# Five early transposes moved from transfers to TensorE, with the weight loads and the LN2 chain reordered

## The diff under test

Five more transposes go over TensorE: q and k of chunks 0 and 1, and LN1 of chunk 4. They use the same two PSUM tiles (kva, kvb) and the same pair of copies as the LN1 transposes; the state in those tiles is zeroed after the last of them, inside `outputs(0)`. The three groups of transfers leave the SyncE queue. `wo` is loaded right behind `wv`; the four slices of `wf` wait for the k transposes of chunks 2, 3, 4 and 5; the loads of x for chunks 3 and 4 move up by one or more weight slices. In the loop the LN2 transpose of chunk i - 6 is issued ahead of the q and k transposes of chunk i. At the end, ScalarE and VectorE take parts of the LN2 chain and of the last scores in another order. Below is the diff, cut to its core.

```diff
...
-            return 16 * ((c - 4) // 2 + 1)
+            return 16 * ((c - 5) // 2 + 1)
+        def slotq(c):
+            return 16 * (c // 2)
+        T_LN = {0: 0, 1: 1, 2: 2, 3: 3, 4: 6}
+        T_Q = {0: 4, 1: 7}
+        T_K = {0: 5, 1: 8}
...
+            def transpose(n, src):
+                if n >= 2:
+                    pe.wait_ge(a_T, n)
+                    pe.wait_ge(v_T, n)
+                for half, dst in enumerate((bank(4), bank(5)) if n == 1 else (kva, kvb)):
+                    for j in range(4):
+                        k = 4 * half + j
+                        m = pe.matmul(dst[:, j * 128:j * 128 + 128], src[:, k * 128:k * 128 + 128],
+                                      ident[:], start=True, stop=True, skip_group_check=True)
+                    m.then_inc(p_T, 1)
             def ln_transpose(c):
                 pe.wait_ge(a_ln1, c + 1)
-                if c >= 2:
-                    pe.wait_ge(a_T, c)
-                    pe.wait_ge(v_T, c)
-                for half, dst in enumerate((bank(4), bank(5)) if c == 1 else (kva, kvb)):
-                    for j in range(4):
-                        k = 4 * half + j
-                        m = pe.matmul(dst[:, j * 128:j * 128 + 128],
-                                      ln1[c % 2][:, k * 128:k * 128 + 128], ident[:],
-                                      start=True, stop=True, skip_group_check=True)
-                    m.then_inc(p_T, 1)
+                transpose(T_LN[c], ln1[c % 2])
+            def q_transpose(c):
+                pe.wait_ge(v_phi, c + 1)
+                transpose(T_Q[c], phi[c % 2][:, 0:D])
+            def k_transpose(c):
+                pe.wait_ge(v_phi, c + 1)
+                transpose(T_K[c], phi[c % 2][:, D:2 * D])
             def first_slice(w, name, a, chunks, done):
...
-                pe.wait_ge(d_qT[c % 2], slot(c))
-                pe.wait_ge(d_kT[c % 2], slot(c))
+                if c < 2:
+                    pe.wait_ge(a_T, T_K[c] + 1)
+                    pe.wait_ge(v_T, T_K[c] + 1)
+                else:
+                    pe.wait_ge(d_qT[c % 2], slotq(c))
...
                                       va[:, h * 65:h * 65 + 65],
                                       start=False, stop=(j == 3), skip_group_check=True)
                 m.then_inc(p_Y, 1)
+                if c == 0:
+                    pe.wait_ge(v_init, 1)
+                    pe.wait_ge(a_T, 9)
+                    pe.wait_ge(v_T, 9)
+                    pe.matmul(kva[:, 0:455], zero[:, 0:128], zero[:, 0:455], start=True,
+                              stop=False, skip_group_check=True)
+                    pe.matmul(kvb[:, 0:65], zero[:, 0:128], zero[:, 0:65], start=True,
+                              stop=False, skip_group_check=True)
                 if c < N - 1:
                     pe.wait_ge(v_phi, c + 1)
                     for a in range(8):
...
-            for a in range(WS):
+            for a in (0, 1, 2):
                 first_slice(wv, "wv", a, (0, 1, 2), p_v)
-            pe.wait_ge(a_T, P0 + 1)
-            pe.wait_ge(v_T, P0 + 1)
+            q_transpose(0)
+            first_slice(wv, "wv", 3, (0, 1, 2), p_v)
+            k_transpose(0)
             for half in range(2):
                 pe.wait_ge(a_v, half + 1)
                 proj_half(half, ln1T[3], wq, half, p_q)
+            ln_transpose(4)
             for half in range(2):
                 pe.wait_ge(a_v, half + 3)
                 proj_half(2 + half, ln1T[3], wk, half, p_k)
-            pe.wait_ge(v_init, 1)
-            pe.matmul(kva[:, 0:455], zero[:, 0:128], zero[:, 0:455], start=True, stop=False,
-                      skip_group_check=True)
-            pe.matmul(kvb[:, 0:65], zero[:, 0:128], zero[:, 0:65], start=True, stop=False,
-                      skip_group_check=True)
+            q_transpose(1)
             pe.wait_ge(a_q, 8)
             pe.wait_ge(a_k, 8)
             scores(0)
             for half in range(2):
                 pe.wait_ge(a_v, half + 5)
                 proj_half(4 + half, ln1T[3], wv, half, p_v)
+            k_transpose(1)
             pe.wait_ge(a_v, 8)
             outputs(0)
-            pe.wait_ge(d_1T[0], slot1(4))
+            pe.wait_ge(a_T, T_LN[4] + 1)
+            pe.wait_ge(v_T, T_LN[4] + 1)
             for half in range(2):
                 proj_half(half, ln1T[0], wq, half, p_q)
...
                 if has(c - 2):
                     ve.wait_ge(p_kv, c - 1)
-                    ve.wait_ge(d_qT[c % 2], slot(c - 2))
-                    ve.wait_ge(d_kT[c % 2], slot(c - 2))
+                    if c < 4:
+                        ve.wait_ge(p_T, 2 * (T_K[c - 2] + 1))
+                    else:
+                        ve.wait_ge(d_qT[c % 2], slotq(c - 2))
+                        ve.wait_ge(d_kT[c % 2], slotq(c - 2))
                 ve.tensor_tensor(out=phi[c % 2][:], in0=rot[:], in1=qk[c % 3][:],
...
-            ln_evict(0)
-            ln_evict(1)
+            t_evict(0, ln1T[0])
+            t_evict(1, ln1T[1])
             ln_stats(2, -1)
-            ln_evict(2)
+            t_evict(2, ln1T[2])
             ln_stats(3, -1)
             rope(0)
-            ln_evict(3)
+            t_evict(3, ln1T[3])
+            ln_stats(4, -1)
             feature(0)
-            rope(1)
-            ln_stats(4, -1)
+            rope_products(1)
+            t_evict(4, qT[0])
+            rope_parts(1)
+            t_evict(5, kT[0])
             feature(1)
-            rope(2)
+            t_evict(6, ln1T[0])
+            rope_products(2)
+            t_evict(7, qT[1])
+            rope_parts(2)
             causal(0)
-            ln_stats(5, -1)
+            t_evict(8, kT[1])
             divide(0)
             feature(2)
+            ln_stats(5, -1)
             rope_products(3)
             causal(1)
             rope_parts(3)
...
             residual1(N - 4)
+            causal(N - 1)
             ln_stats(N + 3, N - 4)
-            causal(N - 1)
             residual2(N - 6)
             divide(N - 1)
             residual2(N - 5)
...
             def ln_first(c):
                 ac.wait_ge(v_nmr, c + 1)
-                if 2 <= c < 6:
-                    ac.wait_ge(p_T, 2 * (c - 1))
-                elif c >= 6:
+                if 2 <= c < 7:
+                    ac.wait_ge(p_T, 2 * (T_LN[c - 2] + 1))
...
-            ln_evict(0)
-            ln_evict(1)
+            t_evict(0, ln1T[0])
+            t_evict(1, ln1T[1])
             ln_rstd(2, -1)
             ln_first(2)
-            ln_evict(2)
+            t_evict(2, ln1T[2])
             for c in range(P0):
                 evict_q(c, 2 * c)
             ln_rstd(3, -1)
             ln_first(3)
             for c in range(P0):
                 evict_k(c, 2 * c)
-            ln_evict(3)
+            t_evict(3, ln1T[3])
             exponent(0)
-            for c in range(P0):
-                evict_v(c, 2 * c)
-            exponent(1)
             ln_rstd(4, -1)
             ln_first(4)
+            t_evict(4, qT[0])
+            evict_v(0, 0)
+            evict_v(1, 2)
+            t_evict(5, kT[0])
+            evict_v(2, 4)
+            exponent(1)
             evict_q(3, 0)
+            t_evict(6, ln1T[0])
             evict_k(3, 2)
+            t_evict(7, qT[1])
             evict_A(0)
             evict_v(3, 4)
-            ln_rstd(5, -1)
+            t_evict(8, kT[1])
             exponent(2)
-            ln_first(5)
             state(1)
             evict_q(4, 0)
+            ln_rstd(5, -1)
             evict_A(1)
+            ln_first(5)
             evict_v(4, 4)
...
                 evict_v(i, 4)
+                if i == N - 1:
+                    ln_second(i - 6)
                 evict_A(i - 1)
                 exponent(i)
-                ln_second(i - 6)
+                if i < N - 1:
+                    ln_second(i - 6)
                 if i == I0:
                     for a in range(WS):
...
             for c in (N - 6, N - 5):
                 ln_rstd(c + 7, c)
                 ln_second(c)
+            evict_A(N - 1)
             ln_rstd(N + 3, N - 4)
-            evict_A(N - 1)
             ln_second(N - 4)
             for c in (N - 3, N - 2, N - 1):
...
             load_w(wq, wq_d, "wq", 3)
             load_w(wk, wk_d, "wk", 0)
+            load_x(3)
             load_w(wk, wk_d, "wk", 1)
-            load_x(3)
             load_w(wk, wk_d, "wk", 2)
             load_w(wk, wk_d, "wk", 3)
             load_w(wv, wv_d, "wv", 0)
+            load_x(4)
             load_w(wv, wv_d, "wv", 1)
             load_w(wv, wv_d, "wv", 2)
             load_w(wv, wv_d, "wv", 3)
-            load_x(4)
             load_x(5)
-            gp.wait_ge(p_v, 6)
-            load_w(wo, wo_d, "wo", 0)
+            for a in range(WS):
+                load_w(wo, wo_d, "wo", a)
+            load_r(0)
             load_x(6)
-            gp.wait_ge(p_k, 8)
-            load_w(wo, wo_d, "wo", 1)
-            gp.wait_ge(p_v, 8)
```

(44 more changed lines are left out.)

## What the kernel has to compute

```python
x = x + attn(layernorm(x))         # below
x = x + layernorm(x) @ sign(Wf).T

def attn(x):
    q, k, v = x @ Wq.T, x @ Wk.T, x @ Wv.T       # split into 16 heads
    q, k = elu(rope(q)) + 1, elu(rope(k)) + 1
    # per head, over the tokens t in order:
    #   K_sum += k_t ;  KV += outer(k_t, v_t)
    #   y_t = (q_t @ KV) / max(q_t @ K_sum, 1e-6)
    return Y @ Wo.T
```

## Where the time went without the edit

| | |
|---|---|
| time, median of 3 runs | 724.02 us (722.32 to 724.94) |
| profiled execution: its own time, span of its slowest core (core 0) | 728.16 us, 726.6 us |
| spans of the 8 cores in it | 705.8 (core 3) to 726.6 us |
| core 0, busy share of the span: TensorE, VectorE, ScalarE, GpSimd | 88%, 64%, 49%, 9% |
| core 0, TensorE busy in 65 to 80 us, 80 to 90 us, 110 to 120 us, 120 to 140 us | 5.13, 5.37, 3.15, 8.67 us |
| core 0, granted TensorE clock in the same stretches (1.00 is 2.4 GHz) | 0.75, 0.52, 0.84, 0.65 |
| core 0, 160 to 680 us: TensorE busy, granted clock | 505.79 of 520 us, 0.99 |
| core 0, 680 to 727 us: TensorE busy, granted clock | 30.67 of 47 us, 0.90 |

### Profiler output for the unedited kernel

The page is one execution under the profiler, slowest core; times in us unless marked ns, Lnnn a source line. Parts: engine busy times, 40 slices in busy tenths (PEclk is TensorE's granted clock), DMA queues, the critical chain, the costliest instruction groups (busy, mean ns, idle before and its releaser), DMA issues.

```text
span 726.6 us, 13664 instructions; the slowest of 8 cores (705.8 to 726.6 us)
## 1 busy us (share of the span) xinstructions
PE 639.6 (88%) x4626; PEld 302.9 (42%) x4626; DVE 465.8 (64%) x691; ACT 353.8 (49%) x566; POOL 63.1 (9%) x115
## 2 busy tenths in 40 slices
PE   3888372789999999999999999999999999987782
PEld 1333141344444444444444444444444444433331
DVE  4166262386777777777777777777777777773451
ACT  3237161369555555555555555555555555541120
POOL 5001020100000000000000000000000000000000
PEclk9999597799999999999999999999999999997997
DMA  8999999754777789566885669977889955554432
GB/s 171 176 188 126 161 162 109 158 112 79 161 160 160 111 153 181 128 148 148 148 129 153 156 150 160 160 160 160 124 143 158 176 130 130 115 108 98 102 72 87
DMA packets 184500, 101.90 MB, mean 140 GB/s; under 512 B 167024, under 2 KB 167280, under 8 KB 184432
## 3 DMA queue, kind: packets, MB, share of 16 engines
q1 hardware_dynamic: 165888, 42.82, 43.2%
q0 software_dynamic: 18544, 58.20, 32.7%
HBM read 53.81 MB, written 16.78 MB: 97 GB/s over the span
## 4 chain that ended last, share of the span: by engine, by line
PE 74%; DMA 13%; DVE 5%; issue 2%; ACT 2%; SPq 2%; POOL 1%; DVEq 0%; ACTq 0%; POOLq 0%
PE R L156 67%; DMA wv<-wvT 6%; DMA kT<-phi 3%; DMA lnAT<-lnA 3%; PE R L207 2%; PE R L234 2%; PE R L226 1%; PE kva L244 1%; DVE bn L430 1%; DMA lnBT<-lnB 1%; SPq L875 1%; SPq L876 1%; DMA xs<-x 1%; ACT qk L698 1%; DVE rot L493 1%
## 5 line engine op out<-in xcount | busy, mean ns | idle before, releaser
L156 PE MATMUL R<-wq,lnAT 128*128 128x512 bf16 x464 | 107.6, 386 | 13.6 <-DMA lnAT<-lnA 13.6
L156 PE MATMUL R<-wo,YT 128*128 128x512 bf16 x512 | 117.5, 383 | 2.1 <-DVE xr L547 1.1
L156 PE MATMUL R<-wf,lnBT 128*128 128x512 bf16 x448 | 105.8, 391 | 10.9 <-DMA lnBT<-lnB 6.7
L156 PE MATMUL R<-wk,lnAT 128*128 128x512 bf16 x464 | 107.2, 385 | 0.0
L156 PE MATMUL R<-wv,lnAT 128*128 128x512 bf16 x464 | 104.9, 379 | 0.0
L477 DVE TENSOR_TENSOR rot<-qk,tabS_s 128x2048 bf16<-128x2048 bf16 x32 | 39.2, 1225 | 57.1 <-ACT qk L683 56.6
L715 ACT CAST Asb<-R 128x512 bf16<-128x512 f32 x128 | 65.9, 610 | 18.8 <-PE R L207 18.8
L677 ACT CAST qk<-R 128x512 bf16<-128x512 f32 x64 | 36.8, 588 | 76.4 <-PE R L156 70.9
L156 PEld LDWEIGHTS R<-wo,YT 128*128 128x128 bf16 x512 | 48.2, 99 | 60.7 <-issue 5.2
L156 PEld LDWEIGHTS R<-wf,lnBT 128*128 128x128 bf16 x448 | 44.7, 100 | 66.7 <-issue 17.3
L156 PEld LDWEIGHTS R<-wq,lnAT 128*128 128x128 bf16 x464 | 43.7, 99 | 64.8 <-issue 16.9
(11 more groups left out here) (74 smaller groups left out, 656.8 us busy)
## 6 DMA issues: line engine op xcount, KB each, us to landing
xs<-x POOLq DMA_DIRECT2D x30, 512.0 KB, 7.8
xr<-x POOLq DMA_DIRECT2D x29, 512.0 KB, 4.7
out<-xr POOLq DMA_DIRECT2D x29, 512.0 KB, 5.6
wq<-wqT POOLq DMA_DIRECT2D x4, 512.0 KB, 16.4
wk<-wkT POOLq DMA_DIRECT2D x4, 512.0 KB, 26.4
wv<-wvT POOLq DMA_DIRECT2D x4, 512.0 KB, 36.0
wo<-woT POOLq DMA_DIRECT2D x4, 512.0 KB, 11.2
wf<-wfT POOLq DMA_DIRECT2D x4, 512.0 KB, 13.7
```

The costliest lines, as they stand in the source:

```text
L156: m = pe.matmul(bank(b), lhs[:, k, :], w[:, k * D + half * 512:k * D + half * 512 + 512], start=(k == 0), stop=(k == 7))
```

## Timing with the edit

The edit saved 2.6% of the run time.

| | before | after |
|---|---|---|
| time, median | 724.48 us (722.32 to 725.51) | 705.29 us (702.77 to 706.94) |
| ratio after / before | | 0.9742, 95% interval 0.9704 to 0.9779 |
| spans of the 8 cores, profiled execution | 705.8 to 726.6 us | 688.3 to 704.7 us |

The change takes 2.6% off. Times and means leave out executions in the slower of two states, in which the cores of one die take longer, and the profiled execution of the kernel before counts as one (the median of its cores 0 to 3 is 719.3 us, of its cores 4 to 7 711.3 us), so its stages are read from cores 4 to 7.

The account below looks back on a forecast made before the run. At the start TensorE was taken as bounded by transposing transfers. About 13 us, 7 to 8 us and 1 us, about 21 off core 0's 726.6, give near 706; less 4 us for the profiled execution, 704 us, range 694 to 714.

Parts of the forecast that it names:

- 20 us at the start: Start of the pipeline, core 0: about 13 us from the first wait plus 7 to 8 us from the second.
- 1 us in the drain: End of the program: the reordered LN2 chain was counted as 1 us of gain.
- the 4 us by which the profiled execution lies above the median: Whole time: 4 us subtracted from core 0's forecast end near 706 us, to come to 704 us.
- the 28.7 us of waits that the forecast read on core 0: Start, core 0: TensorE waits 13.56 us for LN1 of chunk 4 and 15.11 us for the k transpose of chunk 3.
- The wait of 13.6 us for the transposed LN1 of chunk 4: TensorE after chunk 0, core 0: removing it gains 13.6 + 2.4 - 3.1, about 13 us.
- The second wait, for a k transpose: TensorE, k transpose of chunk 3, core 0: about half of 15.11 us comes back, 7 to 8 us.
- wf in time for its sign: Load of wf, now behind the k transposes: should arrive just in time for its sign.
- The case against the change: wf lands after ScalarE reached its sign, ScalarE stands 20 us or more, time 727 us; slower was given 0.04.
- The reordered LN2 chain: Drain at the end of the program: its new order was counted as 1 us of gain.
- core 3 near 698: Core 3, waits of 3.0 and 8.6 us: can win 7 or 8 us of its 705.8, ending near 698.
- core 0, as the slowest, near 706: End of core 0: 726.6 us less 21 us gives near 706 us.

## Looking back

### Why the time was right and the reasons were not

**The main cause.** The measured gain (724.5 to 705.3 us, ratio 0.9742) has two main sources, and the five transposes, on which the forecast built first, are neither of them. The LN2 order, tried alone, took 1.5% off (ratio 0.9848, interval 0.9801 to 0.9896): at the end of the loop a wait of 5.6 to 7.0 us went. The order of the weight loads alone took 1.2% (0.9882, interval 0.9852 to 0.9912). The five transposes alone took 0.3% (0.9968, interval 0.9944 to 0.9991). The mean of the cores, which varies less between executions than the time (standard deviation 1.2 against 2.2 us in 13 executions of the kernel before), ranks the two: the LN2 order alone took 8.6 us off it (709.5 to 700.9), the load order 3.2 (706.3), both together without the transposes 11.0 (709.6 to 698.6), and the transposes alone added 3.1 (712.6). The load order helps the slowest core most, by 8.0 us (720.8 to 712.8).

**The time.** 704 us were forecast with a range of 694 to 714, and 705.3 us were measured. The sum was made on core 0: 20 us at the start and 1 us in the drain, off its 726.6 us, give 706. Less the 4 us by which the profiled execution lies above the median, that is 702; 704 comes out only with the 1.6 us by which the time of that execution (728.16 us) lies above its span, which the sum does not name. The sum came near because errors cancelled: in the mean of the cores the start gave about 9 us less 2 us lost in the loop, and the drain gave about 10. Core 0 did come to the scores of chunk 6, the start of the loop, 17.5 us earlier (176.8 to 159.3 us). But in one execution each of two kernels that differ from the kernel before only in the order of LN2 it was there at 161.7 and 158.2 us. So more than half of the 28.7 us of waits that the forecast read on core 0 belonged to the one execution that it read, and it is in part luck that the number is right.

**The wait of 13.6 us for the transposed LN1 of chunk 4, priced at 13 us: this step failed.** The wait did go, on every core. With the transposes alone it went too, and the loop began (scores of chunk 6, mean of the cores) at 163.7 us, within the 159.5 to 166.0 us of the kernels that keep the old start. The wait had only been the first place where TensorE met the transfers. On core 4 it came to the scores of chunk 2 and stood there 20.6 us. The transfers had run at half their share (0.50) in 50 to 65 us: the transposes were gone, and the loads of wo were still held back by waits for TensorE. They then ran beside the transposes of chunk 2, of which that of k took 18.7 us to land. With the loads in the changed order and the transposes on TensorE, the transfers are full in that stretch, wo is in by 71 us, and they idle half of the next stretch (core 4 of the changed kernel: us, TensorE busy, its weight loads, VectorE, ScalarE, GpSimd, granted clock, DMA share, GB/s):

```profile
50.00:65.00 15.00, 14.93 (x93) 7.46 (x91) 11.49 (x12) 9.44 (x15) 0.00 (x0) 1.00 1.06 167
65.00:80.00 15.00, 12.90 (x137) 6.84 (x135) 11.56 (x17) 11.04 (x21) 0.00 (x0) 1.00 0.47 139
```

The k transpose of chunk 2 now took 4.4 us. So what counts is neither which wait is taken away nor that the transfers are always busy, but which loads run beside a transpose that TensorE is about to need. Two results agree with that. Loading in the new order alone brought the loop forward to 158.8 us although TensorE waited more at first, with wo beside the transposes of chunk 0 (scores of chunk 0 at 72.8 us instead of 62 to 65). And releasing one slice of wf later removed the remaining wait of 7 us at the scores of chunk 4, only to have it back at the transpose of Y, beside which the loads then ran: the loop began at 155.7 us either way. What the transposes add on top of the loads is 3.2 us at the start of the loop (155.7 against 158.9 us); in the mean of the cores 1.9 us (696.7 against 698.6), and in the time it is between nothing and 1.7% (0.9742 against 0.9824 without them, intervals 0.9704 to 0.9779 and 0.9774 to 0.9874), which is left open.

The Trainium skill, "VectorE: DVE Perf Modes", section "The three transpose paths", lists 390 ns for a 128 by 128 transpose on TensorE and 1309 ns by the crossbar of the transfers, and its rules advise TensorE where PSUM will do. The trace agrees on the direction (eight of them took 0.61 us on TensorE, the transfers of q on core 4 of the kernel before 3.0 to 24.1 us from issue to landing), but the run with the transposes alone shows that the price of one operation is not the price of the wait.

**The second wait, for a k transpose, expected to halve.** Roughly right in size: before, the longest wait for a k transpose was 8.6 to 17.2 us on the eight cores, at chunk 2 or 3; after, it is 5.8 to 11.3 us, at chunk 4; on core 0, where the forecast was made, it fell from 15.1 to 8.9 us. But the forecast had no weights beside these transposes, and the changed kernel itself makes the wait that is left: the slice of wf released by the k transpose of chunk 3 runs beside the transposes of chunk 4, and on core 2 the k transpose of chunk 4 took 16.2 us to land, where another took 4.4. The Trainium skill, "DMA: Bandwidth & Descriptors", section "Issuing engines are not separate DMA queues", says that transfers of different issuing engines run on the same 16 engines and interleave; the trace agrees, since with that slice moved away the 7.05 us wait of core 4 for that k transpose went.

**wf in time for its sign.** Right. The case against the change was a wf that lands too late, with ScalarE standing 20 us at its sign and a time of 727 us. On no core did ScalarE wait for wf. On core 2 the last slice landed at 142.3 us, and the four signs ran without a gap from 144.1 us.

**The reordered LN2 chain, counted as 1 us: mis-sized tenfold.** The step from the scores of chunk 30 to those of chunk 31 fell from 29.1 to 20.7 us, and the rest of the drain by 1.5 us. The row was there before the change: a single wait of 5.6 to 7.0 us for the transposed LN2, on every core, with 16 matmuls behind it that ran largely at half clock (6.40 instead of 3.63 us on core 5, granted clock 0.56). The forecast does not name it. The queue order of the loop alone removed it (30 to 31 in 20.9 us), so the cause of the wait is the queue: SyncE issued q and k of chunk 31 ahead of a transpose that was wanted at once.

**The price in the loop, not foreseen.** With the old queue order each core of the kernel before takes 464.7 us from chunk 6 to chunk 30. With the new one it is 464.7 to 473.1 us, the mean 467.0 us in the changed kernel, because the k transposes now come behind LN2 in the queue and some scores wait 1 to 4 us for them. The order pays 8 us once, at the end, and costs some 2 us on the way. The queue order alone shows only 0.4% in the time (0.9964, interval 0.9920 to 1.0009); in the mean of the cores it took 4.8 us off (709.6 to 704.8), near the 6 us that this leaves. The rest of the 8.6 us of the whole LN2 order came with the reordered work of ScalarE and VectorE at the end: the part behind the scores of chunk 31 took 52.6 us with it and 55.0 without, and what else it gave stays open.

**Slowest core and mean core.** The forecast had core 3 near 698 and core 0, as the slowest, near 706; they came out at 690.5 and 698.2 us, and core 2 set the end with 704.7. Over all timed executions the transposes alone made the mean core slower (709.5 to 712.6 us) and the slowest faster (718.1 to 717.0 us): they make the cores alike more than they make them quick.

### What to carry to other kernels

Where loads and transposes share the transfers, look at what runs beside a transpose that TensorE is about to need. Taking transposes off the transfers paid only once the loads moved into the time that this freed; loads that stayed behind their waits met the next transposes instead. A wait at the start can also belong to one execution, so read it on all cores and in more than one. Go through every single long wait in the rows, the one in the drain too, and look at what stands ahead of it in its queue; a queue that waits in program order should issue first what is needed first, and a change of order that helps once at the end may cost a little in the iterations before (here 8 us won and some 2 lost; making it only at the end was not tried).

### What the runs showed of the hardware

One transposing transfer took 4.4 us from issue to landing, and another of the same size 16.2 us, when a slice of wf and two loads of x started within 1.3 us of its issue (k transposes on core 2 of the kernel after). On core 4 the k transpose of chunk 2 took 18.7 us beside slices of wo and wf (the transposes alone) and 4.4 us in the kernel after. The start of the program differed by 6.5 us between single executions, on two chips, of two kernels with the same start (mean of the cores at the scores of chunk 6: 159.5 and 166.0 us), while the loop of the kernel before takes 464.7 us on each core, to a tenth of a microsecond.
